# Leaky relu of two softmaxes as a ScalarE parametric relu in place of a scaled copy and a VectorE maximum

## The diff under test

The scaled copy on ScalarE becomes a parametric relu with slope 0.01 below zero; it reads the PSUM bank and writes the SBUF tile. It takes over the signal of the maximum, which goes, with the semaphore between the two. VectorE's order is otherwise the same, with the calls taken out; ScalarE's order is the same, with the new function in the place of the old.

```diff
 # VectorE
-            def score_leaky(p, b):
-                wait(dve, "scores_scaled", p, b + 1)
-                z = zt[:, b, :, :].rearrange("p h m -> p (h m)")
-                dve.tensor_tensor(z, z, ps[:, SCORES_BANK[p.k][b], :], ALU.max).then_inc(S["scores_leaky"], 1)
...
-            def score_leaky2(p, s=None):
-                wait_part(dve, "scores2_scaled", p, s)
-                z = ps[:, bank(SCORES2_BANK, p, s), 0:2 * P].rearrange("p (b m) -> p b m", b=2)[:, part(s), :]
-                dve.tensor_tensor(yt[p.e][:, part(s), :], yt[p.e][:, part(s), :], z, ALU.max).then_inc(part_done("scores2_leaky", s), 1)
...
 # ScalarE
-            def score_scaled(p, b):
+            def score_leaky(p, b):
                 wait(act, "scores_done", p, b + 1)
                 wait(act, "exps_done", p, H * (b + 1), lag=1)
-                act.activation(zt[:, b, :, :].rearrange("p h m -> p (h m)"), ps[:, SCORES_BANK[p.k][b], :], ACT.Copy, scale=LEAKY_ALPHA).then_inc(S["scores_scaled"], 1)
+                act.activation(zt[:, b, :, :].rearrange("p h m -> p (h m)"), ps[:, SCORES_BANK[p.k][b], :], ACT.Prelu, alpha=LEAKY_ALPHA)\
+                   .then_inc(S["scores_leaky"], 1)
...
-            def score_scaled2(p, s=None):
+            def score_leaky2(p, s=None):
                 wait_part(act, "scores2_done", p, s)
                 wait(act, "exps2_done", p, lag=1)
                 z = ps[:, bank(SCORES2_BANK, p, s), 0:2 * P].rearrange("p (b m) -> p b m", b=2)[:, part(s), :]
-                act.activation(yt[p.e][:, part(s), :], z, ACT.Copy, scale=LEAKY_ALPHA).then_inc(part_done("scores2_scaled", s), 1)
+                act.activation(yt[p.e][:, part(s), :], z, ACT.Prelu, alpha=LEAKY_ALPHA).then_inc(part_done("scores2_leaky", s), 1)
```

More of the change, by code:

```diff
@@ L245, in build @@
                 "rows_third rows_copied"),
-            (2, "scores_done scores_scaled scores_leaky scores_max sums_inverted "
+            (2, "scores_done scores_leaky scores_max sums_inverted "
                 "probs_ready probs_transposed at_hi at_lo"),
@@ L254, in build @@
             (1, "rows2_done rows2_second rows2_third rows2_copied scores2_done "
-                "scores2_scaled scores2_leaky scores2_max sums2_inverted probs2_ready "
+                "scores2_leaky scores2_max sums2_inverted probs2_ready "
                 "probs2_transposed probs2_copied"),
@@ L273, in build @@
             "out_done out_exp out_less out_elu "
-            "scores2_done scores2_scaled scores2_leaky scores2_max sums2_inverted probs2_ready probs2_transposed probs2_copied "
+            "scores2_done scores2_leaky scores2_max sums2_inverted probs2_ready probs2_transposed probs2_copied "
             "normal2_scaled x2_ready h3t_done h3t_hi h3t_lo last_done result_ready").split()}
@@ L888, in _ @@
             adj_rows(); ht_low(pair(0)); degree(); f_cols_split(pair(0)); norm1_stats(pair(3)); l1w_low(); norm1_var(pair(3)); deg_weights()
-            wv_low(pair(0), 0); f_cols_split(pair(1)); out_score_sums(0); score_leaky(pair(0), 0); out_score_sums(1); norm1_shift(pair(3))
-            soft_max(pair(0), 0); score_leaky(pair(0), 1); out_score_sums(2); soft_max(pair(0), 1); out_score_sums(3); soft_sum(pair(0), 0)
-            out_score_sums(4); soft_sum(pair(0), 1); out_score_sums(5); wv_low(pair(0), 1); wv_low(pair(0), 2); wv_low(pair(0), 3)
@@ L892, in _ @@
[L892 to L899, removed]
@@ L900, in _ @@
-            gh_low(pair(2), 3); at_low(pair(3), 0); out_elu(pair(0)); at_low(pair(3), 1); wh2_scores(pair(1)); elu(pair(2), 0); rows2_copy(pair(1))
-            elu(pair(2), 1); hidden_whole(pair(0)); score_leaky2(pair(1)); soft_max2(pair(1)); elu(pair(2), 2); soft_sum2(pair(1)); soft2(pair(1))
+            wv_low(pair(0), 0); f_cols_split(pair(1)); out_score_sums(0); out_score_sums(1); norm1_shift(pair(3)); soft_max(pair(0), 0)
+            out_score_sums(2); soft_max(pair(0), 1); out_score_sums(3); soft_sum(pair(0), 0); out_score_sums(4); soft_sum(pair(0), 1)
@@ new lines, in _ @@
+            out_score_sums(5); wv_low(pair(0), 1); wv_low(pair(0), 2); wv_low(pair(0), 3); at_low(pair(0), 0); out_score_sums(6); soft_max(pair(1), 0)
+            at_low(pair(0), 1); out_score_sums(7); f_cols_split(pair(2)); soft_sum(pair(1), 0); out_scores_low(); soft_max(pair(1), 1)
+            elu(pair(0), 0); soft_sum(pair(1), 1); at_low(pair(1), 0); elu(pair(0), 1); f_cols_split(pair(3)); elu(pair(0), 2); gh_low(pair(1), 0)
+            soft_max(pair(2), 0); gh_low(pair(1), 1); elu(pair(0), 3); soft_max(pair(2), 1); at_low(pair(1), 1); soft_sum(pair(2), 0)
@@ new lines, in _ @@
+            soft_sum(pair(2), 1); gh_low(pair(1), 2); gh_low(pair(1), 3); soft_max(pair(3), 0); wh2_scores(pair(0)); at_low(pair(2), 0)
+            rows2_copy(pair(0)); soft_max(pair(3), 1); soft_sum(pair(3), 0); at_low(pair(2), 1); elu(pair(1), 0); soft_max2(pair(0)); elu(pair(1), 1)
+            soft_sum(pair(3), 1); soft_sum2(pair(0)); soft2(pair(0)); gh_low(pair(2), 0); elu(pair(1), 2); gh_low(pair(2), 1); gh_low(pair(2), 2)
+            elu(pair(1), 3); gh_low(pair(2), 3); at_low(pair(3), 0); out_elu(pair(0)); at_low(pair(3), 1); wh2_scores(pair(1)); elu(pair(2), 0)
@@ L902, in _ @@
+            rows2_copy(pair(1)); elu(pair(2), 1); hidden_whole(pair(0)); soft_max2(pair(1)); elu(pair(2), 2); soft_sum2(pair(1)); soft2(pair(1))
             elu(pair(2), 3); gh_low(pair(3), 0); gh_low(pair(3), 1); add_b2(pair(0)); gh_low(pair(3), 2); gh_low(pair(3), 3); norm2_stats(pair(0))
             out_elu(pair(1)); norm2_var(pair(0)); norm2_shift(pair(0)); wh2_scores(pair(2)); residual2(pair(0)); rows2_copy(pair(2))
-            norm3_stats(pair(0)); elu(pair(3), 0); norm3_var(pair(0)); hidden_whole(pair(1)); score_leaky2(pair(2)); soft_max2(pair(2))
@@ L905, in _ @@
[L905 to L916, removed]
@@ L917, in _ @@
-            add_mi_last(pair(3), 1); result(pair(3), 1)
+            norm3_stats(pair(0)); elu(pair(3), 0); norm3_var(pair(0)); hidden_whole(pair(1)); soft_max2(pair(2)); soft_sum2(pair(2)); soft2(pair(2))
+            elu(pair(3), 1); elu(pair(3), 2); norm3_shift(pair(0)); add_b2(pair(1)); elu(pair(3), 3); norm2_stats(pair(1)); norm2_var(pair(1))
+            out_elu(pair(2)); norm2_shift(pair(1)); wh2_scores(pair(3)); h3t_low(pair(0)); residual2(pair(1)); rows2_copy(pair(3))
+            norm3_stats(pair(1)); hidden_whole(pair(2)); norm3_var(pair(1)); add_mi(pair(0), 0); soft_max2(pair(3), 0); soft_max2(pair(3), 1)
@@ new lines, in _ @@
+            mj_low(pair(0), 0); soft_sum2(pair(3), 0); mj_low(pair(0), 1); soft_sum2(pair(3), 1); norm3_shift(pair(1)); soft2(pair(3), 0)
+            soft2(pair(3), 1); add_mi(pair(0), 1); add_b2(pair(2)); result(pair(0)); norm2_stats(pair(2)); h3t_low(pair(1)); norm2_var(pair(2))
+            out_less_here(pair(3), 1); out_less_here(pair(3), 0); out_elu(pair(3), 1); out_elu(pair(3), 0); norm2_shift(pair(2)); add_mi(pair(1), 0)
+            mj_low(pair(1), 0); add_mi(pair(1), 1); mj_low(pair(1), 1); residual2(pair(2)); norm3_stats(pair(2)); norm3_var(pair(2)); result(pair(1))
@@ new lines, in _ @@
+            norm3_shift(pair(2)); hidden_last(pair(3)); norm2_stats_last(pair(3)); norm2_var(pair(3)); h3t_low(pair(2)); scale2_first(pair(3), 0)
+            scale2_first(pair(3), 1); residual2_last(pair(3), 0); residual2_last(pair(3), 1); norm3_stats(pair(3), 0); norm3_stats(pair(3), 1)
+            add_mi(pair(2), 0); norm3_var(pair(3)); center3_here(pair(3), 0); center3_here(pair(3), 1); mj_low(pair(2), 0); mj_low(pair(2), 1)
+            add_mi(pair(2), 1); h3t_low(pair(3), 0); result(pair(2)); deg_rstd_here(pair(3)); h3t_low(pair(3), 1); add_mi_last(pair(3), 0)
@@ L920, in _ @@
+            result(pair(3), 0); add_mi_last(pair(3), 1); result(pair(3), 1)
         @block.scalar
@@ L1138, in _ @@
             norm1(pair(2)); out_high(0); out_high(1); out_high(2); out_high(3); l1w_high(); ht_copy(pair(1)); ffn_high(); rows_copy(pair(0))
-            wv_high(pair(0), 0); score_scaled(pair(0), 0); score_scaled(pair(0), 1); rows_copy(pair(1)); norm1(pair(3)); soft_exp(pair(0), 0)
-            soft_exp(pair(0), 1); wv_high(pair(0), 1); wv_high(pair(0), 2); wv_high(pair(0), 3); score_scaled(pair(1), 0); h_high(pair(2))
-            at_high(pair(0), 0); score_scaled(pair(1), 1); at_high(pair(0), 1); ht_copy(pair(2)); soft_exp(pair(1), 0); elu_exp(pair(0), 0)
+            wv_high(pair(0), 0); score_leaky(pair(0), 0); score_leaky(pair(0), 1); rows_copy(pair(1)); norm1(pair(3)); soft_exp(pair(0), 0)
@@ L1142, in _ @@
+            soft_exp(pair(0), 1); wv_high(pair(0), 1); wv_high(pair(0), 2); wv_high(pair(0), 3); score_leaky(pair(1), 0); h_high(pair(2))
+            at_high(pair(0), 0); score_leaky(pair(1), 1); at_high(pair(0), 1); ht_copy(pair(2)); soft_exp(pair(1), 0); elu_exp(pair(0), 0)
             out_scores_high(); ht_copy(pair(3)); elu_exp(pair(0), 1); soft_exp(pair(1), 1); rows_copy(pair(2)); h2_high(pair(0), 0)
```

(14 more changed lines are left out.)

## The computation

```python
def gat_heads(x, adj, W, a):                  # x: [B,128,F], W: [H,F,O]
    Wh = einsum('bnf,hfo->bhno', x, W)
    f1 = einsum('bhno,ho->bhn', Wh, a[:, :O]); f2 = einsum('bhno,ho->bhn', Wh, a[:, O:])
    e = f1[:, :, :, None] + f2[:, :, None, :]
    e = where(e > 0, e, 0.01 * e)             # the leaky step
    e = where(adj > 0, e, -1e9)
    return einsum('bhnm,bhmo->bhno', softmax(e, -1), Wh)

h = relu(layernorm(x))                        # x: [64,128,256]
h = elu(gat_heads(h, adj, W_heads, a_heads))  # 4 heads of 256, concatenated to 1024
out = elu(gat_heads(h, adj, W_out, a_out))    # 1 head of 256
x = x + layernorm(relu(out @ w1 + b1) @ w2 + b2 + out) * gamma + beta
h = relu(layernorm(x))
return x + deg * (h @ Wi.T + b) + adj @ (h @ Wj.T)
```

## Where the time went without the edit

| | |
|---|---|
| median time | 160.41 us |
| profiled execution: span of its slowest core, core 7 | 156.9 us |
| spans of the eight cores in it | 150.6 to 156.9 us |
| granted TensorE clock, mean of core 7 / of core 1 | 0.946 / 1.000 |
| busy: PE / VectorE / ScalarE / GpSimd | 136.5 / 108.9 / 93.5 / 93.9 us |
| chain that ended last: PE / VectorE / issue / DMA / GpSimd / ScalarE | 54 / 20 / 7 / 7 / 5 / 4 % |

### Profiler output for the unedited kernel

How to read it: one execution, slowest core, us unless ns; L and a number is a source line. 1 busy time by engine, 2 the same in 40 slices (tenths; PEclk the granted TensorE clock), 3 DMA queues, 4 the chain that set the end, 5 groups by cost and what they waited for, 6 DMA issues and landing times.

```text
span 156.9 us, 2680 instructions; the slowest of 8 cores (150.6 to 156.9 us)
## 1 busy us (share of the span) xinstructions
PE 136.5 (87%) x864; PEld 118.1 (75%) x864; DVE 108.9 (69%) x273; ACT 93.5 (60%) x235; POOL 93.9 (60%) x97
## 2 busy tenths in 40 slices
PE   5049897299999999999999999999999978983992
PEld 1059785258799788999899998999899757862670
DVE  1304899998992557598582467849486899686963
ACT  8205898078857448899892569545774557414221
POOL 2100789689995525835995287568998693442500
PEclk9999999959975559999999999999999999999999
DMA  6799990000000000000000000000000001001011
GB/s 102 153 278 402 288 327 23 2 4 2 0 0 0 0 4 0 2 0 4 0 2 4 0 0 0 6 0 0 0 4 0 0 0 66 1 22 46 6 67 67
DMA packets 3006, 7.39 MB, mean 47 GB/s; under 512 B 432, under 2 KB 816, under 8 KB 2864
## 3 DMA queue, kind: packets, MB, share of 16 engines
q1 hardware_dynamic: 2992, 7.22, 15.3%
HBM read 6.17 MB, written 1.05 MB: 46 GB/s over the span
## 4 chain that ended last, share of the span: by engine, by line
PE 54%; DVE 20%; issue 7%; DMA 7%; POOL 5%; ACT 4%; SPq 1%; DVEq 0%; ACTq 0%
PE ps L1205 51%; DMA xa<-in_x 7%; PE ps L1352 2%; DVE f_split L642 2%; DVE l1w_lo L591 1%; DVE c_st L595 1%; DVE deg_bias L580 1%; POOL late L461 1%; DVE lend L826 1%; DVE at_lo L839 1%; POOL lend L468 1%; POOL wo L489 1%; DVE a_st L595 1%; POOL h_lo L433 1%; POOL lend L498 1%
## 5 line engine op out<-in xcount | busy, mean ns | idle before, releaser
L433 POOL TENSOR_TENSOR h_lo<-lend,h_hi 128x512 fp32r<-128x512 f32 x16 | 20.6, 1290 | 8.3 <-ACT h_hi L1035 8.2
L1205 PE MATMUL ps<-wo_hi,h_hi 128*128 128x258 f32 x64 | 18.7, 292 | 0.0
L1205 PE MATMUL ps<-wo_lo,h_hi 128*128 128x258 f32 x64 | 18.1, 283 | 0.0
L1205 PE MATMUL ps<-wo_hi,h_lo 128*128 128x258 f32 x64 | 18.1, 282 | 0.0
L440 POOL TENSOR_SCALAR lend<-lend 128x512 f32<-128x512 f32 x16 | 10.1, 635 | 10.1 <-ACT lend L980 10.1
L1205 PE MATMUL ps<-gh_hi,wh_hi 128*128 128x256 f32 x48 | 14.0, 293 | 0.0
L1002 ACT ACTIVATE lend<-lend,zm 128x128 f32<-128x128 f32 x32 | 12.4, 395 | 2.2 <-DVE zm L686 2.2
L1205 PE MATMUL ps<-gh_hi,wh_lo 128*128 128x256 f32 x48 | 13.5, 282 | 0.0
L1205 PE MATMUL ps<-gh_lo,wh_hi 128*128 128x256 f32 x48 | 13.5, 281 | 0.0
L673 DVE SCALAR_TENSOR_TENSOR lend<-lend,ps 128x512 f32<-128x512 f32 x16 | 10.9, 680 | 2.8 <-POOL lend L440 2.8
L980 ACT ACTIVATE lend<-ps 128x512 f32<-128x512 f32 x16 | 9.5, 593 | 5.0 <-PE ps L1205 4.5
(11 more groups left out here) (195 smaller groups left out, 458.3 us busy)
## 6 DMA issues: line engine op xcount, KB each, us to landing
xa<-in_x SPq DMA_DIRECT2D x4, 256.0 KB, 9.7
lend<-in_w_heads_t SPq DMA_DIRECT2D x2, 512.0 KB, 8.5
lend<-in_w_heads SPq DMA_DIRECT2D x2, 512.0 KB, 10.0
wo<-in_w_out SPq DMA_DIRECT2D x1, 1024.0 KB, 10.9
rows_bc<-in_rows SPq DMA_DIRECT2D x1, 768.0 KB, 14.1
out<-res SPq DMA_DIRECT2D x3, 256.0 KB, 2.1
l1w_sb<-in_l1w SPq DMA_DIRECT2D x1, 512.0 KB, 12.3
ffn_sb<-in_ffn SPq DMA_DIRECT2D x1, 512.0 KB, 13.0
```

The lines of the kernel that those rows point to most:

```text
L433: pool.tensor_tensor(h2_lo[:, u, :, :].rearrange("p c n -> p (c n)"), h2v[u % 2][:, :], h2_hi[:, u, :, :].rearrange("p c n -> p (c n)").bi ...
L1205: return pe.matmul(out_, lhs, rhs, start=start, stop=stop)
```

## Timing with the edit

New time over old: 1.0165, so slower.

The changed kernel took 160.43 us (median) against 160.11 us of the kernel before. The ratio is 1.0165, with a 95% interval of 1.0083 to 1.0247; it is formed from undisturbed runs alone, two of the changed kernel's four, so it is not the quotient of the two medians. Timed again, 13 runs against 23, the changed kernel took 159.44 us and the kernel before 159.14 us, ratio 1.0006 (0.9953 to 1.0058). So the change made nothing faster, and the 1.7% of the first comparison did not come back.

A forecast was written before the change was run, and what follows sets the result against it. TensorE was taken to bound the kernel from 45 to 106 us; 0.4 us saved in the tail and about 0.2 us in the opening, 0.6 us of 160.41 us, gave 159.8 us, range 157.8 to 161.6 us.

The forecast's parts named there:

- TensorE bounds the middle: From 45 us to 106 us TensorE sets the pace; a faster softmax beside it only adds slack.
- The parametric relu costs what the copy costs, and the table stays: ScalarE, both softmaxes: 596 ns per 128x512 tile, as the scaled copy; one table load of 1.3 us if exponential shares its set.
- the feared reloads: ScalarE, relus alternating with exponentials: some 20 table loads, 26 us, giving about 173 us; chance of slower 0.11.
- The opening, about 0.2 us: Before 45 us: first pair's exponentials come some 0.5 us earlier, TensorE has other work; 0 to 0.4 us saved, about 0.2.
- The tail, 0.39 us: Near the end: last pair's two half maxima, on the chain ahead of the 0.21 us row maximum, are saved: 0.39 us.

## Review

### Why the prediction was right in the middle and wrong at the end

The main cause of the outcome: VectorE's 6.9 us were saved where another engine set the pace, and with the shorter instruction stream came a pause of 0.30 us in front of one instruction on the path, which cost 0.43 us. The kernel went from 159.14 us to 159.44 us in 23 and 13 runs (ratio 1.0006, 0.9953 to 1.0058), no difference that the time can show; the first comparison had given 1.0165 (1.0083 to 1.0247). The prediction was 159.8 us, a gain of 0.6 us on 160.41 us. That the times lie within 1 us of 159.8 us is no merit of its account: the kernel before, beside which the 159.44 us were taken, took 159.14 us, and the gain was not there.

**TensorE bounds the middle: right.** The chain of waits has the same 12.18 us of unbroken matmuls before and after. From the start of a stretch of 25 matmuls near 46 us to the end of GpSimd's first product with gamma near 107 us it is 60.95 us before and 61.05 us after, though some 4 us of VectorE's maxima are gone in between.

**The parametric relu costs what the copy costs, and the table stays: right.** 596 ns before and after, one table load of 1283 ns in both; the feared reloads did not come. The Trainium skill says, in "ScalarE activation tables: per-element evaluation and per-set limits", section "What a function is on this engine", that with the same operands an instruction costs the same whichever table it reads; the trace agrees, with 596 against 596 ns.

**The opening, about 0.2 us: too much.** From the start of the stretch of 31 matmuls, with the first scores, to the start of the next one of 25 the chain took 45.22 - 30.43 = 14.79 us before and 46.88 - 32.14 = 14.74 us after: 0.05 us. These are the lines of the chain before:

```profile
30.43 7.57 PE ps L1205 x31
...
45.22 5.48 PE ps L1205 x25
```

**The tail, 0.39 us: the step that failed.** The prediction held that the two half maxima "are on the chain ... this is saved, and what follows is VectorE's queue and then the last matmuls". They were on the chain, but a second path, through GpSimd, ended in the same place at the same time: at VectorE's sum of the feed-forward result with its bias b2, third pair. This is the timeline of the kernel before, VectorE and GpSimd:

```profile
127.44 1.28 POOL L461 TENSOR_TENSOR late<-wo,late 128x512 fp32r<-128x512 f32 x1
...
129.52 0.14 DVE L733 SCALAR_TENSOR_TENSOR c_nm<-c_mv,c_rs 128x2 f32<-128x2 f32 x1
130.46 0.69 DVE L804 TENSOR_TENSOR wo<-ps,rows_bc 128x512 f32<-128x512 f32 x1
```

And of the changed one:

```profile
129.64 1.27 POOL L461 TENSOR_TENSOR late<-wo,late 128x512 fp32r<-128x512 f32 x1
130.87 0.71 POOL L419 TENSOR_TENSOR c_rs<-c_ve,minus_half 128x2 f32<-128x2 f32 x1
131.62 0.16 DVE L720 SCALAR_TENSOR_TENSOR c_nm<-c_mv,c_rs 128x2 f32<-128x2 f32 x1 [0.19 <-POOL c_rs L419]
132.69 0.69 DVE L791 TENSOR_TENSOR wo<-ps,rows_bc 128x512 f32<-128x512 f32 x1
```

Against the start of GpSimd's hidden subtraction (L461), the sum with b2 (L804, L791) starts 3.02 us later before and 3.05 us later after. VectorE now waits 0.19 us for GpSimd's reciprocal root, and then for the matmuls that GpSimd's subtraction releases: they end at 132.67 us, and the sum starts at 132.69 us. When GpSimd was relieved, by cutting one of its sums to 8 columns in both kernels, the changed kernel reached the sum with b2 0.38 us earlier than the kernel before, counted from GpSimd's hidden subtraction of the pair ahead (17.18 against 17.56 us). The cut itself made this stretch 0.3 us longer in the kernel before, by another meeting of VectorE and GpSimd that both kernels have, so what counts is the difference of the two: the saving was real, and GpSimd's queue had swallowed it.

**A loss that the prediction did not have: 0.43 us.** VectorE's first residual addition starts after a pause of 0.30 us in which nothing is waited for, in all eight cores. GpSimd's elu subtraction beside it ends 0.48 us after that addition in both kernels, so it takes 1.06 us where it took 0.68, and the chain through GpSimd to TensorE's next matmuls takes 7.48 us where it took 7.05. Nothing behind it wins this back: from the end of GpSimd's product with gamma, ahead of the pause, to the end of the span it is 61.65 to 61.73 us in the eight cores before and 62.09 to 62.31 us in the sixteen cores of two traces of the changed kernel. The pause goes with how many instructions stand ahead in VectorE's queue, not with the work: with ten memsets put at the head of that queue, where VectorE idles, the pause was gone and the chain took 7.04 us; with the change made in the first softmax alone, eight instructions gone from that queue instead of thirteen, it took 7.04 us as well. With the ten memsets a pause of 0.39 us stood 128 rows further on in the trace's list of VectorE, in the last pair's norm, and the time was 160.09 us, no better. With five memsets neither pause was to be seen (7.07 us, and 43.71 us from there to the end), and the sum of the two stretches was that of the kernel before. The row number alone does not decide: the kernel before, and the two with ten memsets and with the first softmax alone, pass the row of the first pause, 187, with 0.03 us between it and the instruction ahead. What makes the pause is not shown by the trace. The Trainium skill, in "Runtime: NRT & Kernel Launch", section "Instruction fetch mechanics", has an engine's instructions fetched in blocks of 256 while it runs, at a cost that is mostly hidden; no run here shows the fetch itself, and the two places seen are 128 rows apart.

**The rest of the first comparison is not the change's.** Of the 2.2 us between the two profiled spans 1.71 us stood ahead of the first score matmuls, where both kernels do the same; the loads of x landed a median of 11.9 us after their issue there, and 9.7 us in the kernel before. On cores that kept the full clock, the time from the start of the span to the end of GpSimd's first product with gamma was 99.9 to 101.2 us before (five cores) and 99.7 to 100.8 us with the change (four cores, second trace). The granted clock does not separate the two slowest cores: either was granted half the clock, 1.2 of 2.4 GHz, for 3.41 us and later for 13.65 us. In the changed kernel the longer of these shows in slices 13 to 15 of 40, with TensorE's busy digit at 9 in them and in the slices just ahead. Nor did the change lower the clock: its mean over all cores was 0.970 in 13 executions of the changed kernel and 0.968 in 22 of the kernel before (0.965 with one more, of 168.21 us). Why the first comparison came out at 1.0165 is not shown further; the times of the changed kernel in it, 159.38 to 161.10 us, lie within the 157.08 to 161.41 us that it took later. Of the changed kernel's eight cores none kept the full clock in its first trace and four did in its second, with spans from 150.9 us at 1.000 to 159.1 us at 0.946. The slowest core sets the time, so a difference of 0.4 us disappears in it.

### What to carry to other kernels

Before counting an instruction on the chain as saved, look at what ends next at the instruction where its path joins another: here VectorE and GpSimd came to one sum within 0.05 us of each other, and the gain of 0.39 us stopped at 0.0. An "issue" gap that appears in every core after instructions were only taken out can belong to a place in the queue; a few instructions without use at its head, where the engine idles, show it. Where the spans of eight equal cores differ by 6 us, compare the stretch between two named instructions, which held to 0.02 us here, before the total.

### What the runs showed of the hardware

VectorE paused for 0.28 to 0.39 us at row 187 or row 315 of its list in the trace, with nothing waited for, in every core of a kernel or in none: at row 187 in all 32 cores of the four traces with VectorE's queue as the change leaves it, and in none of the 24 of the three with the queue before. With five memsets, or with the first softmax alone changed, both rows passed without a pause, so the row number alone does not decide; what does is open.

GpSimd and VectorE held each other up for most of an instruction: a product on 128x2 elements took 1.25 us beside GpSimd's sum of 1.27 us, and ended 0.02 us after it, where it took 0.14 us without; GpSimd's elu step took 1.06 us beside VectorE's addition of two SBUF tiles, and 0.68 us when the addition had begun earlier. The Trainium skill's "GPSIMD Engine Reference", section "1. Specifications", gives the SBUF interfaces as shared with VectorE, with contention against VectorE instructions that have two SBUF inputs; these rows agree with it, as both of VectorE's instructions here read two SBUF tiles.
